# Last expert stage of a vision tower: the weight matrix of the first product made the stationary operand

**Profile.** The page is one execution under the profiler, slowest core; times in us unless marked ns, Lnnn a source line. Parts: engine busy times, 40 slices in busy tenths (PEclk is TensorE's granted clock), DMA queues, the critical chain, the costliest instruction groups (busy, mean ns, idle before and its releaser), DMA issues. The chain is left out here.

```text
span 2692.3 us, 32226 instructions
## 1 busy us (share of the span) xinstructions
PE 2187.0 (81%) x10180; PEld 1528.1 (57%) x10180; DVE 1476.1 (55%) x2387; ACT 1047.2 (39%) x2332; POOL 1125.1 (42%) x897
## 2 busy tenths in 40 slices
PE   7896529957899999999774499879997999827996
PEld 5565317735555555555443278645664667625774
DVE  5465404454999999999966445431244256421223
ACT  3213103317888888888722333211221033311210
POOL 1200455532989898898841010040143045232111
PEclk9696659957999999999985669679895889858997
DMA  7003123340111111111100000310121000231112
GB/s 262 11 1 78 42 73 108 88 138 32 48 48 48 48 48 48 48 48 48 48 1 24 0 12 2 82 42 7 46 65 57 1 1 1 50 128 47 35 34 78
DMA packets 73269, 136.45 MB, mean 51 GB/s; under 512 B 12809, under 2 KB 60056, under 8 KB 68181
## 3 DMA queue, kind: packets, MB, share of 16 engines
q1 hardware_dynamic: 59030, 108.90, 13.4%
q0 software_dynamic: 14080, 25.53, 2.8%
HBM read 91.14 MB, written 46.28 MB: 51 GB/s over the span
## 5 line engine op out<-in xcount | busy, mean ns | idle before, releaser
L1748 POOL TENSOR_TENSOR mamba_seen<-mamba_state,mamba_c_all 128x774 f32<-128x774 f32 x256 | 440.8, 1740 | 85.6 <-DVE mamba_state L2045 82.0
L2045 DVE TENSOR_TENSOR_SCAN mamba_state<-mamba_decay,mamba_inject_ps 128x774 f32<-128x774 f32 x256 | 450.0, 1758 | 1.9 <-ACT mamba_decay L1954 1.9
L1828 PE MATMUL mamba_y_ps<-mamba_seen,bimamba_ident 128*128 128x387 f32 x1024 | 376.2, 489 | 1.6 <-POOL mamba_seen L1748 1.5
L1954 ACT ACTIVATE mamba_decay<-mamba_dt,mamba_A 128x256 f32<-128x256 f32 x768 | 329.6, 499 | 10.6 <-DVE mamba_state L2045 9.0
L2031 DVE TENSOR_TENSOR mamba_inject_ps<-mamba_dtu,mamba_b_ps 128x774 f32<-128x774 f32 x256 | 248.0, 969 | 23.0 <-PE mamba_b_ps L1814 13.8
L1828 PEld LDWEIGHTS mamba_y_ps<-mamba_seen,bimamba_ident 128*128 128x128 f32 x1024 | 176.7, 192 | 86.5 <-POOL mamba_seen L1748 3.9
L2699 POOL TENSOR_TENSOR collab_keys<-collab_k_all,collab_mixing 108x1548 f32<-108x1548 f32 (+1 forms) x32 | 89.8, 2826 | 143.3 <-issue 85.1
L1364 DVE COPY geluexp_mlp_turned<-geluexp_mlp_turned_ps 128x768 f32<-128x768 f32 x40 | 38.3, 958 | 174.7 <-PE geluexp_mlp_turned_ps L1288 174.7
L1814 PE MATMUL mamba_b_ps<-mamba_parts,bimamba_sel 128*128 128x258 bf16 x256 | 71.9, 281 | 62.3 <-DVE mamba_inject_ps L2031 58.7
L1246 POOL DMA_INDIRECT geluexp_z<-geluexp_mlp_sent_rows,geluexp_mlp_rows x40 | 38.9, 972 | 189.0 <-DVE geluexp_mlp_sent_rows L1372 183.7
L1279 PE MATMUL geluexp_mlp_hid_ps<-geluexp_up,geluexp_mlp_xt 96*128 x320 | 111.8, 492 | 0.1
(11 more groups left out here) (683 smaller groups left out, 4835.4 us busy)
## 6 DMA issues: line engine op xcount, KB each, us to landing
mamba_c_all<-mamba_c SPq DMA_DIRECT2D x32, 1032.0 KB, 5.5
grouped_xs<-embed_empty SPq DMA_DIRECT2D x1, 7760.0 KB, 27.5
grouped_mlp_rows<-grouped_xs SPq DMA_DIRECT2D x20, 388.0 KB, 3.3
grouped_x_tok<-grouped_z SPq DMA_DIRECT2D x16, 384.0 KB, 6.4
geluexp_up<-in_geluexp_up SPq DMA_DIRECT2D x1, 4608.0 KB, 25.7
geluexp_down<-in_geluexp_down SPq DMA_DIRECT2D x1, 4608.0 KB, 36.2
shared_xs<-embed_empty SPq DMA_DIRECT2D x1, 3880.0 KB, 35.0
geluexp_xs<-embed_empty SPq DMA_DIRECT2D x1, 3880.0 KB, 41.4
```

What stands on the lines that cost most here:

```text
L1748: pool.tensor_tensor(seen[:, s % SEEN_BUFS].rearrange("p (c n) -> p c n", c=IC), state[:, s % STATE_BUFS].rearrange("p (c n) -> p c n", c=IC),
L1828: mm = pe.matmul(y_ps[:, i, 0:PART], ident[:], seen[:, s % SEEN_BUFS, i * PART:(i + 1) * PART], start=False, stop=(n == STATES - 1))
L1954: ins = act.activation(decay[:, buf, c, :, a:b], by_item(dt[:, t % 2])[:, c, :, a:b], ACT.Exp, scale=A[:, back(t), c, n:n + 1])
L2045: dve.tensor_tensor_scan(flat[0], flat[1], flat[2], 0.0, ALU.mult, ALU.add).then_inc(sem["scanned"], 1)
```

**Old kernel.**

| what | value |
|---|---|
| time, median of 3 runs | 2691.65 us (2690.6 to 2694.68) |
| the profiled execution: its time | 2694.29 us |
| its span, first to last instruction | 2692.3 us |
| granted TensorE clock over the span | 0.849 of full speed |
| PE, DVE, ACT, POOL busy | 81%, 55%, 39%, 42% of the span |
| first climb of the stage to its last scaled row (L1372) | 2442.0 to 2661.9 us |

**Reference program.**

```python
weights, sel = jax.lax.top_k(probs, 2)

def mlp(w1e, w2e):                       # w1e 192 x 768, w2e 768 x 192
    return jax.nn.gelu(toks @ w1e) @ w2e
ys = jax.vmap(mlp)(w1, w2)
res = ys[expert_flat, jnp.arange(cap)] * gate[:, None]
out = jnp.zeros((N, D)).at[token_idx].add(res)
```

**Modification.**

`gelu_experts` calls a function of its own, `ungated_blocks`, in place of `expert_blocks`; the two other expert stages keep `expert_blocks`. In the new function the expert's weights are stationary in the first product and the tokens move, so that the result has the inner units on partitions: `hid_ps` is 128 inner units x (6 groups of 128 units x 128 tokens), which is the layout that `descend` wants. `turn_hid`, `turned` and its copy are gone, and `descend` reads `hid` itself. The stationary operand stands at a fixed address: DVE copies the block's expert weights, 96 x 1536 values, into one of two buffers `held`, after a `value_load` of its own. PE's `value_load` stands ahead of `descend`. `hid` has three slots in place of two and `y_ps` two in place of one.

```diff
+        held = st.sb("held", [HALF, 2, 2, HID])
+        hid = st.sb("hid", [128, HIDS, U, BLK])
+        hid_ps = st.ps("hid_ps", [128, 2, BANKS, 512])
+        y_ps = st.ps("y_ps", [BLK, 2, 512])
...
+                def climb(b):
+                    pe.wait_ge(held_ready, b + 1)
+                    pe.wait_ge(xt_ready, b + 1)
+                    if b >= 2:
+                        pe.wait_ge(hid_ready, b - 1)
+                    for u in range(U):
+                        for j in range(2):
+                            mm = pe.matmul(hid_ps[:, b % 2, u // PER, (u % PER) * BLK:(u % PER + 1) * BLK],
+                                           held[:, b % 2, j, u * 128:(u + 1) * 128], xt[:, b % 2, j, :],
+                                           start=(j == 0), stop=(j == 1))
+                    mm.then_inc(up_done, 1)
+
+                def descend(b, e):
+                    pe.wait_ge(hid_ready, b + 1)
+                    if b >= 2:
+                        pe.wait_ge(y_ready, b - 1)
+                    for u in range(U):
+                        mm = pe.matmul(y_ps[:, b % 2, 0:D], hid[:, b % HIDS, u, :],
+                                       down[:, ds(e * (U * D) + u * D, D)], start=(u == 0), stop=(u == U - 1))
+                    mm.then_inc(y_done, 1)
...
+                for b in range(NB + 1):
+                    if b < NB:
+                        climb(b)
+                    if b + 2 < NB:
+                        turn_x(b + 2)
+                    if b:
+                        descend(b - 1, pe.value_load(home[0:1, b - 1:b], min_val=0, max_val=E - 1))
...
+                for b in range(NB):
+                    if b >= HIDS:
+                        act.wait_ge(y_done, b - HIDS + 1)
+                    act.wait_ge(up_done, b + 1)
+                    act.activation(hid[:, b % HIDS].rearrange("p (a u) t -> p a (u t)", a=BANKS), units(b),
+                                   act_fn).then_inc(hid_ready, 1)
+                    if b + 2 < NB:
+                        take_x(b + 2)
...
+                def hold(b):
+                    e = dve.value_load(home[0:1, b:b + 1], min_val=0, max_val=E - 1)
+                    if b >= 2:
+                        dve.wait_ge(up_done, b - 1)
+                    dve.tensor_copy(held[:, b % 2], up[:, :, ds(e * HID, HID)]).then_inc(held_ready, 1)
+
+                dve.wait_ge(loaded, count)
+                hold(0)
+                hold(1)
+                for b in range(NB):
+                    if b + 2 < NB:
+                        hold(b + 2)
+                    dve.wait_ge(y_done, b + 1)
...
+                    dve.tensor_scalar(sent_rows[:, b % RING, :], y_ps[:, b % 2, 0:D],
+                                      rows[:, q % 3, b % FETCH, D + 1:D + 2], None, ALU.mult).then_inc(y_ready, 1)
```

More of the change, by code:

```diff
@@ L1520, in gelu_experts @@
         xs, z = dram["geluexp_xs"], dram["geluexp_z"]
-        expert_blocks(nc, h, "geluexp", E, K, HID, HID, (HID // 128, 128), ACT.Gelu_apprx_tanh, False, up, down, weights,
-                      r["x_tok"], r["home"], xs, z, r["ident"], r["scattered"],
-                      lambda pool: scatter_rows(pool, r["x_tok"], r["pos"], xs, K, r["scattered"]), None)
+        ungated_blocks(nc, h, "geluexp", E, K, HID, ACT.Gelu_apprx_tanh, up, down, weights, r["x_tok"], r["home"], xs, z,
+                       r["ident"], r["scattered"], lambda pool: scatter_rows(pool, r["x_tok"], r["pos"], xs, K, r["scattered"]))
 ROUTED = (("grouped", 16, 4), ("shared", 8, 2), ("geluexp", 8, 2))
```

118 lines of the change are left out of this document (added).

**Outcome.** New time over old: 0.9907, so faster.

The changed kernel takes 2667.27 us (median of 4 runs, 2660.58 to 2671.59) against 2691.61 us before (4 runs, 2690.60 to 2694.68): ratio 0.9907 (95% interval 0.9894 to 0.9920), 24.3 us less. The profiled execution took 2671.59 us with a span of 2669.9 us.

The account below looks back on a forecast made before the run. PE alone was taken to set the last stage's pace. The terms -26.0 (transposes), +3.2 (climb) and -1.0 (end) sum to -23.8 us, from the median of 2691.65 to 2667.9 us; range 2663 to 2677.

Parts of the forecast that it names:

- Six transposes go: PE, last stage: dropping the transposes of hid saves 0.65 us in each of 40 blocks, -26.0 us.
- Climb turns round: PE's first product: 24 matmuls of 128 columns at 0.111 us take 2.66 us against 2.58, +3.2 us in all.
- The mamba rows: Mamba stage's f32 matmuls of 129 columns with 128 x 128 loads, 0.111 us apiece, taken as climb's spacing.
- rival 1: Climb on PE: each of 24 weight loads stands bare at 0.104 us, 100 us more in all, 2768 us; chance 0.04.
- The prediction's 0.156: Climb's spacing in us by the skill's bf16 ratio: a climb of 3.7 us, kernel slower than before; not used in the sum.
- Descend: PE's second product keeps its 12 matmuls of 192 columns and register addresses: 1.95 us a block, no change.
- The end: After the last climb, the last two descends run one behind the other on PE, saving 0.96, -1.0 us.
- The first climb: Stage's start on PE, mostly at the lower clock: same columns, so left at 4.74 us.
- DVE's hold: DVE's register load and weight copy end 2.6 us (at worst 3.5) after a descend, wanted at 4.8: 0 us.
- PE's register load: Moved ahead of descend: 0.7 to 1.0 us, covered by 2.0 us of queued work on PE, 0 us.
- about 2638: Sign that the forecast is right: the time in us of the stage's last scaling.

Follow-up runs that it names:

- the run with half the columns: Changed kernel with each climb matmul from block 2 on moving 64 of 128 tokens, all weight loads kept: 2663.00 us, ratio 0.9900 to the kernel before.
- the copy on ACT: Changed kernel with the copy of expert weights and its register load moved from DVE to ACT: 2665.19 us, ratio 0.9916 to the kernel before.
- one slot of y_ps: Changed kernel with y_ps back to one slot, descend waiting until the previous block's y is scaled: 2668.72 us, ratio 0.9925 to the kernel before.
- the seven matmuls: Changed kernel with 7 plain f32 matmuls (14 in the trace) on PE before the stage's first rows arrive: 2663.69 us, ratio 0.9905 to the kernel before.

**Why the prediction was right.**

The forecast was 2667.9 us, 23.8 less than before; measured 2667.27, 24.3 less. That the two agree within a microsecond is partly luck: the interval of the ratio is some 3.5 us to either side, and the stage itself took 22.74 less. Its steps:

- *Six transposes go*, 0.65 us a block: shown. Put back, they cost 0.65 and all of the gain.
- *Climb turns round*, 2.66 us: 2.68, spacing 0.112 for 0.111. The mamba rows were the right neighbour. Against rival 1 the run with half the columns shows that a pair's floor, 0.110, is not added to the stream of 128 columns, 0.1075: together they take 0.112. The price that rival 1 gave a bare load, 0.104, was misread, though: the groups of the earlier trace rows differ in more than the rows of their weights, as the first stands in pieces of six matmuls (at 1188.13, 1.31 us to the next start, 0.218 apiece) and the second in pieces of two (at 1194.10, 0.63 us, 0.315), so that more of its time is drain at the end of a piece. No run shows a bare load by itself. The Trainium skill (TensorE: Matmul & The Clock Gate, section Back-to-back issue gap) lets load and matmul together set the spacing, at about 81 ns against 56 for the matmul alone at 128 columns. That something beside the stream has a say the trace bears out, by 0.110 with half the stream; the ratio it does not, as the pair takes 0.112 against the stream's 0.1075. The prediction's 0.156 applied the ratio to the transposes' 0.108, which was the spacing of load and matmul pairs already.
- *Descend* 1.95, unchanged: right.
- *The end*, -1.0: right in kind, by the chain's 3.92 for both descends and by the one wait that returns with one slot.
- *The first climb* "has the same columns, so I leave it at 4.74": a number that one trace could not carry. It took 5.33, as PE's timeline at the start has it:

```profile
2441.00 5.33 PE L1499 MATMUL geluexp_mlp_hid_ps<-geluexp_mlp_xt,geluexp_mlp_held 96*128 96x128 f32 x24
2449.42 0.38 PE L1488 MATMUL geluexp_mlp_xt_ps<-geluexp_ident,geluexp_mlp_rows 128*96 128x128 f32 x2
```

The timeline of before has the end of the same two climbs at the start of this row:

```profile
2449.41 0.38 PE L1268 MATMUL geluexp_mlp_xt_ps<-geluexp_ident,geluexp_mlp_rows 128*96 128x128 f32 x2
```

By starts, two climbs and the transposes between them took 2449.41 - 2442.03 = 7.38 us and now take 2449.42 - 2441.00 = 8.42: 1.04 more, 0.2 of it climb's own term and some 0.8 the clock, which stayed at 0.50 through the window up to 2447 where it had averaged 0.58. That 0.8 is not shown to belong to the change. The changed kernel and the seven others above that put nothing ahead of the stage have the same code here, and the same stretch takes from 7.04 us (the copy on ACT) to 8.43 (one slot of y_ps) in them:

```profile
2432.95 4.30 PE L1499 MATMUL geluexp_mlp_hid_ps<-geluexp_mlp_xt,geluexp_mlp_held 96*128 96x128 f32 x24
2439.99 0.38 PE L1488 MATMUL geluexp_mlp_xt_ps<-geluexp_ident,geluexp_mlp_rows 128*96 128x128 f32 x2
```

The 7.38 of before with climb's 0.2 added lies inside that range. So the moment at which the clock rises varies between executions by more than the difference to be explained. That the first climb is slow by the clock is shown by the seven matmuls.
- *DVE's hold* at 0: right. It was allowed 2.6 us after a descend and took 2550.55 - 2548.64 = 1.91, as the timeline shows (the scaling, then 0.34 idle and the copy; the rest of the register load runs beside the scaling):

```profile
2548.84 0.42 DVE L1571 TENSOR_SCALAR geluexp_mlp_sent_rows<-geluexp_mlp_y_ps,geluexp_mlp_rows 128x192 f32<-128x192 f32 x1 [3.15 <-PE geluexp_mlp_y_ps L1509]
2549.60 0.95 DVE L1558 COPY geluexp_mlp_held<-geluexp_up 96x1536 f32 x1 [0.34 <-issue]
```

- *PE's register load* at 0: right, with the reserve that was worked out, 2.0 us, measured as 1.98. One load and the 0.2 behind it take 0.84 of that; three more used it up, and descend came late by what was over.

The sum by the change's terms as measured is -26.0 + 4.0 - 1.0 = -23.0 us for the stage: the term for climb, +3.2, was 0.8 too small, and the other two came as forecast. With the 0.8 of this execution's clock it is -22.2, and the stage took 22.74 less; reading the starts to 0.01 us makes some 0.4 us of that uncertain over 40 blocks. Period 4.85 for 4.84, last scaling at 2637.69 for "about 2638". Not tried were weights addressed by PE's register straight out of `up`, which would spare the copy, and loads that stand bare.

**What to carry to other kernels.**

When one engine never waits in a stage, price a change in that engine's time per block and ask of each moved step only how much cover it has; here the cover was 2.9 us on DVE and 1.1 us on PE's queue, and each was tested by loading it until it failed. Turning a product round so that its result has the layout of the next one is worth the transposes that go, provided the shorter matmuls still cover their weight loads: at 128 columns in f32, with weights of 96 x 128, they all but do (0.112 us against 0.1075). A register load ahead of work that is already queued is free as long as that queue holds more time than the load takes. A stretch that runs while the clock rises is not to be compared by one trace of each kernel.

**What the runs showed of the hardware.**

- An f32 matmul with a weight load of 96 x 128 of its own has a floor of 0.110 us in these runs: 64 columns go no faster than that, and 128 take 0.112.
- A copy within SBUF on DVE lengthens POOL's indirect sends, 972 to 1267 and 1520 ns; on ACT it does not. The Trainium skill (SBUF — State Buffer, section SBUF: two separate sides) says that such an f32 copy on DVE keeps POOL from writing the descriptors of its transfers. The trace agrees: a send that meets a copy ends 0.85 us behind the copy's end, or 0.12 behind it with several copies in a row, whether 0.34 or 0.45 us of the copy were left when it began.
- The granted clock does not rise at the same moment in every execution: with the same code, two climbs at the start of the stage took 7.04 to 8.43 us. It was still 0.50 in the first climb behind 14 transposes that ended 1.23 us before the first rows, and 1.00 behind 14 passes of plain matmuls of the same length that ran up to them.
